# Passage from the third attention to the second expert layer in lots of two images, its statistics and residual transposes begun in the attention's last steps

## The edit

- In the attention's last steps VectorE takes the statistics of the pairs of images (0, 1), (2, 3) and (4, 5), and GpSimd their power; TensorE transposes `t` of these pairs and ScalarE carries it to `acc`. VectorE also normalises the first pair there.
- The experts' block has only the statistics of images 6 and 7, three pairs to normalise, one pair's transposes of `t`. The normalised tokens are transposed pair by pair, each pair into a bank of its own; ScalarE copies each bank to `lnT` and, rounded, to `xH`, and VectorE takes `xL` from PSUM less `xH`. The router's products go pair by pair. A preload of the Exp table falls away, and the fillers go from `keep_busy(pe, 0, 2)` to `keep_busy(pe, 4, 1)`.
- Layer 0 does what it did.

```diff
+        c4 = {n: sem("chunk4_" + n) for n in "var rst nrm tp xh xl lt rtp acc".split()}
+        def pair_bank(c, cs):
+            return ps[:, c if cs is c4 else 6 + c % 2, :]
+        def pair_high(act, c, cs=c3):
+            act.wait_ge(cs["tp"], c + 1)
+            act.activation(xH[:, c * CH:(c + 1) * CH], pair_bank(c, cs), ACT.Copy).then_inc(cs["xh"], 1)
+        def pair_low(dve, c, cs=c3):
+            dve.wait_ge(cs["xh"], c + 1)
             cols = slice(c * CH, (c + 1) * CH)
+            dve.tensor_tensor(xL[:, cols], pair_bank(c, cs), xH[:, cols].bitcast(F32), ALU.subtract).then_inc(cs["xl"], 1)
+        def tokens_transposed(pe, c, bank):
+            for i in range(4):
+                x = pe.transpose(ps[:, bank, i * P:(i + 1) * P], t[:, i % 2, 2 * c + i // 2, :], ident)
+            x.then_inc(c4["rtp"], 1)
+        def tokens_out(act, c, bank):
+            act.wait_ge(c4["rtp"], c + 1)
+            act.activation(acc[:, c * CH:(c + 1) * CH], ps[:, bank, :], ACT.Copy).then_inc(c4["acc"], 1)
...
@@ experts, gpsimd (layer 1)
+                    pair_pool(pool, 3, c4)
@@ experts, scalar (layer 1)
-                act.preload_act_table(ACT.Exp)
-                        act.wait_ge(fin["tp"], c + 1)
-                        act.activation(acc[:, c * CH:(c + 1) * CH], ps[:, 4 + c, :], ACT.Copy).then_inc(fin["done"], 1)
-                for s in range(S):
-                    act.wait_ge(gs["ltp"], S * layer + s + 1)
-                    act.activation(lnT[:, s, :], flat(ps[:, 2 * s:2 * s + 2, :]), ACT.Copy).then_inc(gs["lt"], 1)
+                        if c == 2:
+                            tokens_out(act, 3, 7)
+                        act.wait_ge(c4["tp"], c + 1)
+                        act.activation(pair_columns(c), pair_bank(c, c4), ACT.Copy).then_inc(c4["lt"], 1)
+                        pair_high(act, c, c4)
@@ experts, tensor (layer 1)
+                    pair_transposes(pe, 0, c4)
+                    pair_transposes(pe, 1, c4)
+                    tokens_transposed(pe, 3, 7)
+                    keep_busy(pe, 4, 1)
+                    pair_transposes(pe, 2, c4)
+                    pair_transposes(pe, 3, c4)
                     for c in range(NCH):
+                        pe.wait_ge(c4["lt"], c + 1)
                         for i in range(4):
+                            x = logits(i % 2 * B + 2 * c + i // 2, pair_columns(c)[:, i * P:(i + 1) * P])
...
+                    pe.wait_ge(c4["xl"], NCH)
@@ experts, vector (layer 1)
-                halves = (0, 1) if layer == 1 else (1,)
-                for s in halves:
-                    ln_moments(dve, chv, [s])
-                    ln_variance(dve, chv, s)
-                for s in halves:
-                    ln_apply(dve, nn, s)
+                    ln_moments(dve, chv, range(S), (6, 7))
+                    pair_variance(dve, chv, 3, c4)
+                    for c in range(1, NCH):
+                        pair_apply(dve, c, c4)
                 upper(0, 0)
+                for c in range(NCH if layer == 1 else 0):
+                    pair_low(dve, c, c4)
@@ block4, gpsimd
+            for c in range(3):
+                pair_pool(pool, c, c4)
@@ block4, scalar
             evacuate(B - 1, 3)
+            for c in range(3):
+                tokens_out(act, c, SB + c)
@@ block4, tensor
             images(pe, step)
+            pe.wait_ge(m3["sb"], 4 * B)
+            pe.wait_ge(m3["done"], 6)
+            tokens_transposed(pe, 0, SB)
             values(B - 1, 3)
+            tokens_transposed(pe, 1, SB + 1)
             out_transposed(B - 1)
             final(B - 1)
+            tokens_transposed(pe, 2, SB + 2)
@@ block4, vector
+            def finished(c):
+                dve.wait_ge(m3["done"], 2 * c + 2)
+                ln_moments(dve, chv, range(S), (2 * c, 2 * c + 1))
+                pair_variance(dve, chv, c, c4)
...
+                if g == 3 and isinstance(b, int) and b == B - 1:
+                    finished(0)
                 if g == 3:
                     evacuate(b, 2)
...
             images(dve, step, count)
+            finished(1)
+            finished(2)
             gather(B - 1, 1)
             copy_out(B - 1)
+            pair_apply(dve, 0, c4)
             add(B - 1)
```

More of the change, by code:

```diff
@@ L815, in build, with pair_variance, pair_pool, pair_apply @@
         c3 = {n: sem("chunk3_" + n) for n in "var rst nrm tp xh xl".split()}
+        c4 = {n: sem("chunk4_" + n) for n in "var rst nrm tp xh xl lt rtp acc".split()}
         def pair(x, c):
             return x[:, :, 2 * c:2 * c + 2]
-        def pair_variance(dve, ch, c):
+        def pair_variance(dve, ch, c, cs=c3):
             ch.wait()
[L823 to L831, removed]
+            dve.tensor_scalar(pair(var, c), pair(mv, c)[:, :, :, 1], LN_EPS, None, ALU.add).then_inc(cs["var"], 1)
+        def pair_pool(pool, c, cs=c3):
+            pool.wait_ge(cs["var"], c + 1)
+            pool.tensor_tensor(pair(rstd, c), pair(var, c), halfs[:, 0:4].rearrange("p (s b) -> p s b", s=S), ALU.pow).then_inc(cs["rst"], 1)
+        def pair_apply(dve, c, cs=c3):
+            dve.wait_ge(cs["rst"], c + 1)
             for s in range(S):
@@ L834, in pair_apply, with pair_transposes, pair_columns @@
                     k = dve.tensor_scalar(xc[:, s, b, :], t[:, s, b, :], mv[:, s, b, 0:1], rstd[:, s, b:b + 1], ALU.subtract, ALU.mult)
-            k.then_inc(c3["nrm"], 1)
-        def pair_transposes(pe, c):
-            pe.wait_ge(c3["nrm"], c + 1)
-            for i in range(4):
[L841 to L851, removed]
-            cols = slice(c * CH, (c + 1) * CH)
-            dve.tensor_tensor(xL[:, cols], ps[:, 6 + c % 2, :], xH[:, cols].bitcast(F32), ALU.subtract).then_inc(c3["xl"], 1)
+            k.then_inc(cs["nrm"], 1)
+        def pair_bank(c, cs):
+            return ps[:, c if cs is c4 else 6 + c % 2, :]
+        def pair_transposes(pe, c, cs=c3):
+            pe.wait_ge(cs["nrm"], c + 1)
+            for i in range(4):
+                x = pe.transpose(pair_bank(c, cs)[:, i * P:(i + 1) * P], xc[:, i % 2, 2 * c + i // 2, :], ident)
+            x.then_inc(cs["tp"], 1)
+        def pair_high(act, c, cs=c3):
[3 more added lines that the diff above has]
+            dve.wait_ge(cs["xh"], c + 1)
+            cols = slice(c * CH, (c + 1) * CH)
+            dve.tensor_tensor(xL[:, cols], pair_bank(c, cs), xH[:, cols].bitcast(F32), ALU.subtract).then_inc(cs["xl"], 1)
+        def pair_columns(c):
+            return lnT[:].rearrange("p s n -> p (s n)")[:, c * CH:(c + 1) * CH]
+        def tokens_transposed(pe, c, bank):
[5 more added lines that the diff above has]
+            act.activation(acc[:, c * CH:(c + 1) * CH], ps[:, bank, :], ACT.Copy).then_inc(c4["acc"], 1)
         LAST_ORDER = ((0, 0), (0, 1), (1, 0), (1, 1), (0, 2), (0, 3), (1, 2), (1, 3))
@@ L948, in _ @@
                     pool.memset(acc[:], 0.0).then_inc(s_rot, 1)
-                for s in range(S):
-                    if layer == 1 or s == 1:
-                        ln_pool(pool, nn, s)
+                if layer == 0:
+                    ln_pool(pool, nn, 1)
+                else:
+                    pair_pool(pool, 3, c4)
                 def lower(j, p):
@@ L992, in _ @@
             def _(act):
-                act.preload_act_table(ACT.Exp)
                 if layer == 0:
+                    act.preload_act_table(ACT.Exp)
                     for name, wh in (("Wq3", wq3H[:]), ("Wk3", wk3H[:]), ("Wv3", wv3H[:]), ("Wo3", wo3[:, 0])):
                         act.activation(wh, wc(name), ACT.Copy).then_inc(w3["h"], 1)
-                if layer == 1:
-                    for c in range(NCH):
-                        act.wait_ge(fin["tp"], c + 1)
-                        act.activation(acc[:, c * CH:(c + 1) * CH], ps[:, 4 + c, :], ACT.Copy).then_inc(fin["done"], 1)
-                for s in range(S):
-                    act.wait_ge(gs["ltp"], S * layer + s + 1)
-                    act.activation(lnT[:, s, :], flat(ps[:, 2 * s:2 * s + 2, :]), ACT.Copy).then_inc(gs["lt"], 1)
+                if layer == 0:
+                    for s in range(S):
+                        act.wait_ge(gs["ltp"], s + 1)
+                        act.activation(lnT[:, s, :], flat(ps[:, 2 * s:2 * s + 2, :]), ACT.Copy).then_inc(gs["lt"], 1)
+                else:
+                    for c in range(NCH):
+                        if c == 2:
[3 more added lines that the diff above has]
+                        pair_high(act, c, c4)
                 act.wait_ge(gs["ep"], layer + 1)
@@ L1043, in _, with logits @@
             def _(pe):
-                if layer == 1:
+                LGB = 6
+                def logits(r, columns):
+                    return pe.matmul(ps[:, LGB, r * E:(r + 1) * E], columns, wc(gate_w), start=True, stop=True)
+                if layer == 0:
+                    for s in range(S):
+                        ln_transposes(pe, nn, gs["ltp"], s)
+                        if s == 0:
```

(40 more changed lines are left out.)

## What the kernel has to compute

```python
def _ln_t(v, eps=1e-05):
    m = jnp.mean(v, axis=-1, keepdims=True)
    s = jnp.var(v, axis=-1, keepdims=True)
    return (v - m) / jnp.sqrt(s + eps)
...
t = t + _L3_attn_ref(_ln_t(t), ...)
t = t + _L3_ffn_ref(_ln_t(t), ...)
x = _from_tokens(t, x)
...
# _L3_ffn_ref: 8 experts, all computed, two of them weighted per token
router_logits = x @ router_w
probs = jax.nn.softmax(router_logits.astype(jnp.float32), axis=-1)
routing_weights, selected_experts = jax.lax.top_k(probs, TOP_K)
...
gate = jax.nn.silu(jnp.einsum('td,edf->tef', x, w1))
up = jnp.einsum('td,edf->tef', x, w3)
h = gate * up * combine[:, :, None]
out = jnp.einsum('tef,efd->td', h, w2)
```

## Where the time went without the edit

| what | value |
|---|---|
| time, median of three runs | 673.28 us (672.97 to 673.38) |
| profiled execution: its own time, and its span | 673.09 us, 671.3 us (9998 instructions) |
| TensorE matmul (PE) busy | 611.6 us (91%) |
| VectorE (DVE) busy | 537.1 us (80%) |
| ScalarE (ACT) busy | 398.6 us (59%) |
| GpSimd (POOL) busy | 147.8 us (22%) |
| ScalarE, 128x512 out of PSUM (`hraw<-ps`, line 1029) | 600 ns each |

### One profiled run, no edit

One profiled execution on the slowest core, in us unless ns is written; L12 is line 12 of the kernel. 1 busy time (PEld: TensorE's weight loads), 2 busy tenths in 40 slices (PEclk: granted clock), 3 DMA queues, 4 the chain that ended last, 5 costly groups with the idle time before them and its releaser, 6 DMA issues. The chain is left out here.

```text
span 671.3 us, 9998 instructions
## 1 busy us (share of the span) xinstructions
PE 611.6 (91%) x3186; PEld 483.3 (72%) x3186; DVE 537.1 (80%) x1150; ACT 398.6 (59%) x785; POOL 147.8 (22%) x114
## 2 busy tenths in 40 slices
PE   6998959988899999999998899999857899999996
PEld 4685457785678888887877777777746578888784
DVE  2637589957778877888697799999969689999986
ACT  3523221102878888888864798999953445555552
POOL 0093456656311101111012011111103011111200
PEclk9698597998999999999997555555558889999998
DMA  5000000001312220221000000000001232222210
GB/s 180 1 0 1 0 1 0 1 1 64 109 65 81 96 95 21 73 94 63 0 1 0 1 2 0 0 0 0 1 1 48 82 124 77 101 83 94 83 36 31
DMA packets 9699, 28.78 MB, mean 43 GB/s; under 512 B 960, under 2 KB 3264, under 8 KB 9536
## 3 DMA queue, kind: packets, MB, share of 16 engines
q1 hardware_dynamic: 9664, 28.34, 12.2%
HBM read 27.15 MB, written 1.18 MB: 42 GB/s over the span
## 5 line engine op out<-in xcount | busy, mean ns | idle before, releaser
L1264 DVE TENSOR_TENSOR hL<-hraw,hH 128x1024 fp32r<-128x1024 f32 (+1 forms) x128 | 131.4, 1053 | 33.4 <-ACT hH L1020 32.8
L1090 PE MATMUL ps<-xH,wH 128*128 128x512 f32 x256 | 104.3, 407 | 4.8 <-DVE hraw L1194 3.0
L1024 ACT ACTIVATE hraw<-ps,bias 128x512 f32<-128x512 f32 x128 | 86.6, 686 | 29.3 <-PE ps L1092 24.8
L1091 PE MATMUL ps<-xL,wH 128*128 128x512 f32 x256 | 103.0, 402 | 0.0
L1092 PE MATMUL ps<-xH,wL 128*128 128x512 f32 x256 | 102.8, 402 | 0.0
L955 POOL TENSOR_TENSOR wL<-wraw,wH 128x1024 fp32r<-128x1024 f32 (+1 forms) x16 | 36.4, 2272 | 235.0 <-DVE wH L1141 235.0
L1102 PE MATMUL ps<-hH,wH 128*128 128x512 f32 x192 | 76.2, 397 | 7.3 <-DVE hL L1264 7.3
L1104 PE MATMUL ps<-hH,wL 128*128 128x512 f32 x192 | 76.0, 396 | 0.0
L1103 PE MATMUL ps<-hL,wH 128*128 128x512 f32 x192 | 75.7, 394 | 0.0
L1029 ACT ACTIVATE hraw<-ps 128x512 f32<-128x512 f32 x64 | 38.3, 600 | 52.3 <-PE ps L1092 50.8
L1020 ACT ACTIVATE hH<-hraw 128x1024 fp32r<-128x1024 f32 x64 | 67.5, 1055 | 1.0
(11 more groups left out here) (238 smaller groups left out, 1199.6 us busy)
## 6 DMA issues: line engine op xcount, KB each, us to landing
G<-gates_scratch SPq DMA_DIRECT2D x32, 512.0 KB, 4.7
wraw<-in_ex SPq DMA_DIRECT2D x8, 514.5 KB, 5.4
wraw<-in_ex SPq DMA_DIRECT2D x8, 384.0 KB, 5.6
w<-in_pack SPq DMA_DIRECT2D x1, 1420.5 KB, 7.9
xs<-in_x SPq DMA_DIRECT2D x4, 256.0 KB, 4.7
out<-acc SPq DMA_DIRECT2D x4, 256.0 KB, 2.1
w<-in_pack SPq DMA_DIRECT2D x1, 501.0 KB, 3.8
gates_scratch<-gT SPq DMA_DIRECT2D x4, 32.0 KB
```

The costliest lines, as they stand in the source:

```text
L1024: act.activation(hraw[:, k % 2, h, :], ps[:, h, :], ACT.Gelu, bias=bias[:, place(k, last)[0], h:h + 1]).then_inc(z["act"], 1)
L1090: pe.matmul(o, wH[:, p, at:at + P], xa, start=True, stop=False)
L1091: pe.matmul(o, wH[:, p, at:at + P], xb, start=False, stop=False)
L1264: dve.tensor_tensor(hL[:, k % 2, g * half:(g + 1) * half, :], src, hi.bitcast(F32), ALU.subtract).then_inc(z["hl"], 1)
```

## A guess before measuring

No engine is full around 504 us; a chain of about 15.2 us between two blocks sets the time. Shortening it wins 6.4 us, the drain gives back 2.3, so 4.1 us faster: 669.2 us, range 667.0 to 671.7.

## Timing with the edit

About level: a run takes 0.48% less time than it did.

| | before | after |
|---|---|---|
| median of 13 runs each | 673.28 us (671.23 to 675.8) | 670.0 us (667.42 to 672.45) |
| ratio after / before, 95% interval | | 0.9952 (0.9932 to 0.9973) |
| profiled execution: its time, and its span | 673.09, 671.3 us | 668.97, 667.2 us |
| PE, DVE, ACT, POOL busy | 611.6, 537.1, 398.6, 147.8 us | 612.3, 535.4, 399.7, 147.9 us |

The ratio is 3.2 us of 673.28, by the interval's ends 1.8 to 4.6. TensorE has no less to do, and VectorE, the engine that lost most, 1.7 us less: the gain is in waiting.

What follows compares the result with a forecast made beforehand.

Steps and rivals of the forecast that it cites:

- The sum: Attention's end to first expert product: 6.4 us won in the block less 2.3 us in the drain, 4.1 us.
- What the drain gives back: Attention's end: VectorE's added statistics delay 1.2 us, third lot of transposes and its copy 1.1 us, together 2.3 us.
- The statistics and normalising in the block: Experts' block: statistics with variance and start some 1.9 us, twelve normalisings 3.1 us, ending at 5.0 us.
- what ends last behind the normalising: Experts' block: last transposes and ScalarE's nine copies end at about 8.0 us, last subtraction at 8.8.
- The low clock: TensorE's clock, 0.5 before the passage, may move the sum by a microsecond or so either way.
- The PSUM operand: Split in experts' block: subtractions no longer wait for GpSimd; one from SBUF took 2.71 us, two from PSUM 1.28.
- The other side: Experts' products: low clock some 10 us longer costs about 4.6 us, drain 1 us longer; 674.8 us; slower 0.05.

## Afterwards

### Why the prediction came out right, with one step wrong, and some luck

**The outcome.** The forecast was 669.2 us, 4.1 us faster; measured were 670.0 us, ratio 0.9952 (0.9932 to 0.9973), or 3.2 us. The main cause: VectorE's statistics of six of the eight images, one pair's normalising and three of the four lots (two images each) of residual transposes were moved into the last image of the attention (its drain), where VectorE otherwise waited. With that part alone the kernel took 670.71 us (ratio to the kernel before 0.9961, 0.9934 to 0.9989); with that part undone and the rest kept, 671.84 us (1.0002, 0.9977 to 1.0028). Which of the pieces moved is worth what was not tested one by one. In the traces, from a common point in the seventh image, the last token is normalised 2.7 us earlier (21.57 to 18.88) and the first expert product starts 1.8 us earlier (27.40 to 25.60).

**What was luck.** The sum credited the passage, from the attention's end to the first expert product, with 4.1 us. In the trace it gave 1.8. The measured 3.2 us lie nearer to 4.1 than that, and where the rest comes from is open, so that the forecast came so near is in part luck.

**What the drain gives back: right.** The forecast was 2.3 us of delay at the end of the attention's block, 1.2 from VectorE's added statistics and 1.1 from the third lot of residual transposes with its copy. Measured were 1.8: the last addition came 0.8 us later, and the experts' block began another 1.0 behind that. With the third lot moved into the experts' block that 1.0 came back: the block began 1.0 us sooner, and the kernel took 668.12 us (ratio 0.9943, within the interval of the changed kernel's 0.9952).

**The statistics and normalising in the block: right.** The end of the normalising was forecast at 5.0 us from the start of the experts' block; measured were 4.8, and before it was 9.3.

**The step that failed: what ends last behind the normalising.** The normalised tokens are transposed, copied and split, and the prediction took ScalarE's nine copies to end 8.0 us into the block and the last subtraction of the split to end at 8.8, and started the first expert product there. The copies ended at 8.9, the subtraction at 9.6, and the product started at 11.55. TensorE's own queue was the end: a lot of residual transposes and a filler stood ahead of the last eight transposes, which began 1.35 us after their tokens were ready (510.51 to 511.86), and behind them stood sixteen router products of 4.65 us in all, which the sum did not have. Before, the same products had taken 3.64 us and ended 1.0 us ahead of the last subtraction, so they cost nothing there. From normalising to first product it took 6.72 us, more than before (5.83). So 6.4 us were credited in the block and 3.6 came (15.16 to 11.55).

**The low clock, seen but given no sign and perhaps too small a size.** The prediction set "a microsecond or so either way" beside its sum. TensorE was busy for 2.25 of the block's first 4 us where it had been for all 4, and had 1.2 GHz until 6.0 us into the block, before until 3.9. With the drain part undone the full clock came 4.6 us into the block, and the same way from normalising to first product, pair by pair, took 4.05 us in place of 6.72; part of that difference is the filler and residual lot that there lay ahead of the wait, and how much the clock has of it was not separated. With two pairs' router products put first the clock stayed at half throughout that way, which took 8.89 us, and the kernel took 672.64 us (ratio 1.0005, 0.9971 to 1.0038): no gain is left. With one more filler of 512 columns in the idle gap the clock rose at 5.7 us, did not fall back among the router's products, and the way took 5.56, while the kernel's 670.16 us are the changed kernel's within noise. The Trainium skill, page TensorE: Matmul & The Clock Gate, section What's actually happening, says that the half clock is the default and that activity releases it; the traces of the kernel before, of the one with the drain part undone and of the one with a filler more agree. The one with the router products first does not plainly: the profile has TensorE busy for all of 508 to 520, at a granted clock of 0.50.

**The PSUM operand: credited for nothing.** The prediction counted the subtractions out of GpSimd's way as a part of the gain, from 2.71 us for one beside GpSimd's split of the weights. With the subtractions reading SBUF again the kernel took 669.51 us (0.9948), and 6.75 us from normalising to product. Their end was not the last end, and the case of 2.71 us didn't arise: VectorE began ahead of GpSimd there, and with the drain part alone, where the split is by halves as before, the subtractions came behind GpSimd's split and took 1.23 us.

**The other side.** The prediction named one way to end slower, at 674.8 us: fewer fillers let the low clock last some 10 us longer into the experts' products. It did not come about: the clock was at half for the first 4.7 us of the products (517.2 to 521.9), against 5.8 before.

**Open.** The profiled execution gained 3.9 us from the common point, of which 1.6 by where a low stretch of the clock fell later; no other trace shows that. Whether the measured 3.2 us hold more than the passage's 1.8, the interval (1.8 to 4.6) doesn't say. Across the seven kernels with the change or a part of it the two go together: first product at 27.78 and 26.33 us, ratios 1.0005 and 1.0002; at 25.60, 25.29, 24.70, 24.61 and 24.46 us, ratios 0.9952, 0.9961, 0.9948, 0.9943 and 0.9944 (before 27.40). That bears out that the start of the first product carries the time, but with one trace a kernel it does not give the rate. Nor is it settled what the pairwise split adds: the kernels with and without it (0.9952 and 0.9961) lie within each other's intervals.

### What to carry to other kernels

Where a block waits for a chain that starts with one engine's statistics, begin the chain for finished tiles in the waits of the block before; then look again for the queue that ends last, since a forecast that follows data from engine to engine misses what merely stands ahead in an engine's order. When work leaves a TensorE stretch, read the granted clock of what follows: a thinner opening may give back a part of what the shorter chain wins, and putting narrow products forward into a gap can cost more than it frees (here the whole gain). Work that only fills a gap, as the third lot of transposes here, belongs behind a block's border if its last product and copy would hold that border.

### What the runs showed of the hardware

- VectorE's subtraction with two SBUF inputs and GpSimd's split of the weights delay each other by who begins first: VectorE second, 2.71 us instead of 1.23 for 1,024 columns; VectorE first, GpSimd 2.79 us instead of 1.81. From PSUM neither was delayed (1.28 us for two, and 1.81). The Trainium skill says so on the page SBUF — State Buffer, section SBUF: two separate sides: the pair of ports is an exclusive lock, held by whichever starts first. The traces agree: the second to begin lost 1.48 us (VectorE) or 0.98 us (GpSimd).
- A router product of 8 columns is no cheap one here: the sixteen of them (32 matmul records) took 3.64 us at the full clock and 4.65 with part of them at half; eight of them (16 records) at half throughout took 3.58.
- TensorE can be busy throughout by the profile and yet stay at 1.2 GHz: with the router products of two pairs put first, it was busy for all 12 us from 508 to 520 at a granted clock of 0.50, with weight loads in 2.97 to 3.77 of every 4 us. With the same products last, the clock rose at 511.7 and fell again at 515.1, among them. The ends of matmuls are modelled, so busy time is not time at the peak.
- Executions come apart well before the passage: GpSimd's second split of the first expert layer's weights started between 184.66 and 187.37 us in the eight traces, in code that all of them share.
